# Linear attention with group normalisation: query weights' low half on GpSimd, a new order of loading and of the first image

### Which function is being tuned?

```python
def _gn(v, G=32, eps=1e-5):                      # group normalisation
    g = v.reshape(B_, G, C_ // G, H_, W_)
    m = jnp.mean(g, axis=(2, 3, 4), keepdims=True)
    s = jnp.var(g, axis=(2, 3, 4), keepdims=True)
    return ((g - m) / jnp.sqrt(s + eps)).reshape(v.shape)

def _L0_conv_ref(x, w_qkv, w_proj, bn_gamma, bn_beta, bn_mean, bn_var):
    xf = x.reshape(B, C, N)
    qkv = jnp.einsum('oc,bcn->bon', w_qkv, xf).reshape(B, C, 3, N).transpose(0, 3, 1, 2)
    q, k, v = jax.nn.relu(qkv[..., 0]), jax.nn.relu(qkv[..., 1]), qkv[..., 2]
    v = jnp.concatenate([v, ones], axis=-1)
    kv = jnp.einsum('bnc,bnv->bcv', k, v)
    out = jnp.einsum('bnc,bcv->bnv', q, kv)
    out = (out[..., :-1] / (out[..., -1:] + EPS)).transpose(0, 2, 1)
    y = jnp.einsum('oc,bcn->bon', w_proj, out)
    scale = bn_gamma / jnp.sqrt(bn_var + BN_EPS)
    return ((y - bn_mean[:, None]) * scale[:, None] + bn_beta[:, None]).reshape(B, C, H, W)

x = x + _L0_conv_ref(_gn(x), w_qkv, w_proj, bn_gamma, bn_beta, bn_mean, bn_var)
```

### Which lines change?

Loading: the qkv weights come in three parts, the keys' part first, then the eight chunks of the first image, then the projection's weights (before, from ScalarE's queue at the start), the values' and the queries' parts, and four more chunks; chunks 12 to 15 follow in slots 0 to 3. Beginning: the weights' scales are taken for keys and queries apart, the latter in slot 1, the constants in slots 3 and 4, and a maximum over partitions goes through a TensorE transpose and a VectorE maximum in place of a GpSimd all-reduce. Up to chunk 15 ScalarE computes the high half from x itself, with a scale and a shift, beside GpSimd's normalisation; later chunks are cast as before. Chunk 0 is normalised and split in two halves, with keys released by each. The bias is added from slot 10 on, up to two chunks in a slot, and not in the slots at an image's end. Image end: the queries' scales come straight from the PSUM bank, the low half of the queries' weights moves from VectorE to GpSimd (a product and a subtraction, with xn as scratch), and the product is computed behind the queries of its half slot.

```diff
+    FIRST = 3 * NCH // 2
+    EARLY = 2 * NCH
...
+    BIASES = NCH + 2
+    bias_at = {}
+    for slot in range(BIASES, NC + 4):
+        due = sum(len(chunks) for chunks in bias_at.values())
+        if slot % NCH not in (0, NCH - 1):
+            bias_at[slot] = range(due, min(due + 2, slot - 1, NC))
...
+        def split_count(g, i=1):
+            return 1 + i if g == 0 else g + 2
...
-            sp.dma_start(w3[:, :, :], wqkv_d).then_inc(s_w3, 16)
-            for g in range(LEAD):
+            sp.dma_start(w3[:, :, part(1)], wqkv_d[:, :, part(1)]).then_inc(s_wk, 16)
+            for g in range(NCH):
+                load(g)
+            sp.dma_start(wp[:, :, :], wproj_d).then_inc(s_wp, 16)
+            sp.dma_start(w3[:, :, part(2)], wqkv_d[:, :, part(2)]).then_inc(s_wv, 16)
+            sp.dma_start(w3[:, :, part(0)], wqkv_d[:, :, part(0)]).then_inc(s_wq, 16)
+            for g in range(NCH, FIRST):
                 load(g)
...
-                if i == 0 and s + LEAD < NC:
+                if i == 0 and FIRST + s < EARLY:
+                    load(FIRST + s)
+                if i == 0 and EARLY <= s + LEAD < NC:
                     load(s + LEAD)
...
-            pool.wait_ge(s_rrm, 1)
-            nc.gpsimd.partition_all_reduce(rall[:, :], rrm[:, :], P, bass.bass_isa.ReduceOp.max
-                                           ).then_inc(s_rall, 1)
...
-            def normalise(g):
+            def normalise(g, at=slice(0, CH)):
                 b = g // NCH
                 pool.wait_ge(s_norm, b + 1)
                 if g:
-                    pool.wait_ge(s_xlo, g)
-                for h in range(H):
-                    nc.gpsimd.tensor_scalar(xn[:, h, :], xs[:, g % XR, h, :], gneg[:, b % 2, h:h + 1],
+                    pool.wait_ge(s_xlo, split_count(g - 1))
+                if b and g % NCH == 2:
+                    pool.wait_ge(s_wqlo, H * b)
+                for h in range(H):
+                    nc.gpsimd.tensor_scalar(xn[:, h, at], xs[:, g % XR, h, at], gneg[:, b % 2, h:h + 1],
                                             grstd[:, b % 2, h:h + 1], ALU.add, ALU.mult).then_inc(s_xn, 1)
...
-            def split_lo(g):
-                pool.wait_ge(s_xhi, g + 1)
-                nc.gpsimd.tensor_tensor(xsp[:, g % SR, 1], xn[:, :, :], xsp[:, g % SR, 0], ALU.subtract
-                                        ).then_inc(s_xlo, 1)
-
-            for g in range(NC):
+            def split_lo(g, i=1, at=slice(0, CH)):
+                pool.wait_ge(s_xn, H * split_count(g, i))
+                pool.wait_ge(s_xhi, split_count(g, i))
+                nc.gpsimd.tensor_tensor(xsp[:, g % SR, 1, :, at], xn[:, :, at], xsp[:, g % SR, 0, :, at],
+                                        ALU.subtract).then_inc(s_xlo, 1)
+
+            def queries_weights(b):
+                g = NCH * (b + 1) + 1
+                product = xn[:, 0, :].rearrange("p (h c) -> p h c", h=H)
+                pool.wait_ge(s_ksr, b + 1)
+                pool.wait_ge(s_xlo, split_count(min(g, NC - 1)))
+                for h in range(H):
+                    nc.gpsimd.tensor_scalar(product[:, h, :], wnq[:, h, :], ksr[:, h:h + 1], None, ALU.mult
+                                            ).then_inc(s_wqf, 1)
+                for h in range(H):
+                    pool.wait_ge(s_wqf, H * b + h + 1)
+                    pool.wait_ge(s_wqhi, H * b + h + 1)
+                    nc.gpsimd.tensor_tensor(bx[:, 1, 1, :, h, :], product[:, h, :].rearrange("p (i c) -> p i c", i=H),
+                                            bx[:, 1, 0, :, h, :], ALU.subtract).then_inc(s_wqlo, 1)
+
+            for i in range(2):
+                half = slice(i * CH // 2, (i + 1) * CH // 2)
+                normalise(0, half)
+                split_lo(0, i, half)
+            for g in range(1, NC):
                 normalise(g)
                 split_lo(g)
+                if g % NCH == 1 and g > 1:
+                    queries_weights(g // NCH - 1)
+            queries_weights(B - 1)
...
-            act.dma_start(wp[:, :, :], wproj_d).then_inc(s_wp, 16)
...
-            def split_hi(g):
-                act.wait_ge(s_xn, H * (g + 1))
+            def split_hi(g, i=1, at=slice(0, CH)):
+                b = g // NCH
+                act.wait_ge(s_norm, b + 1)
                 if g >= SR:
                     act.wait_ge(s_q, 2 * (g - SR + 1))
+                for h in range(H):
+                    last = A.activation(xsp[:, g % SR, 0, h, at], xs[:, g % XR, h, at], ACT.Identity,
+                                        bias=gshift[:, b % 2, h:h + 1], scale=grstd[:, b % 2, h:h + 1])
+                last.then_inc(s_xhi, 1)
+
+            def cast_hi(g):
+                act.wait_ge(s_xn, H * split_count(g))
+                act.wait_ge(s_q, 2 * (g - SR + 1))
                 A.copy(xsp[:, g % SR, 0], xn[:, :, :]).then_inc(s_xhi, 1)
...
-            split_hi(0)
+            for i in range(2):
+                split_hi(0, i, slice(i * CH // 2, (i + 1) * CH // 2))
...
-                        split_hi(s + 1)
+                        if s + 1 < EARLY:
+                            split_hi(s + 1)
+                        else:
+                            cast_hi(s + 1)
...
-                    if i == 1 and 0 <= s - 2 < NC:
-                        if s == 2:
+                    if i == 1:
+                        if s == BIASES:
                             act.wait_ge(s_consts, 1)
-                        add_bias(s - 2)
+                        for g in bias_at.get(s, ()):
+                            add_bias(g)
...
-            def weights_scale():
-
...
+            def keys_scale():
+                dve.wait_ge(s_wk, 16)
+                V.tensor_reduce(rmax[:, 1, :], w3[:, :, C:2 * C], AX, ALU.max, apply_absolute_value=True
+                                ).then_inc(s_wmax, 1)
+                dve.wait_ge(s_wmax, 1)
+                V.tensor_scalar_max(rmax[:, 1, :], rmax[:, 1, :], TINY).then_inc(s_wmax, 1)
+                dve.wait_ge(s_wmax, 2)
+                V.reciprocal(rinv[:, 1, :], rmax[:, 1, :]).then_inc(s_wmax, 1)
+                dve.wait_ge(s_wmax, 3)
+                for h in range(H):
+                    V.tensor_scalar(wnk[:, h, :], w3[:, h, C:2 * C], rinv[:, 1, h:h + 1], None, ALU.mult
+                                    ).then_inc(s_wabs, 1)
+
+            def queries_scale():
+                dve.wait_ge(s_wq, 16)
+                V.tensor_reduce(rmax[:, 0, :], w3[:, :, 0:C], AX, ALU.max, apply_absolute_value=True
+                                ).then_inc(s_qmax, 1)
+                dve.wait_ge(s_qmax, 1)
+                V.tensor_scalar_max(rmax[:, 0, :], rmax[:, 0, :], TINY).then_inc(s_qmax, 1)
+                dve.wait_ge(s_qmax, 2)
+                V.reciprocal(rinv[:, 0, :], rmax[:, 0, :]).then_inc(s_qmax, 1)
+                V.tensor_tensor(rr[:, :], rmax[:, 0, :], rmax[:, 1, :], ALU.mult).then_inc(s_qmax, 1)
+                dve.wait_ge(s_qmax, 4)
+                V.tensor_reduce(rrm[:, :], rr[:, :], AX, ALU.max).then_inc(s_qmax, 1)
+                dve.wait_ge(s_qmax, 5)
+                V.tensor_copy(wide[:, :], rrm[:, 0:1].to_broadcast([P, P])).then_inc(s_rrm, 1)
+                for h in range(H):
+                    V.tensor_scalar(wnq[:, h, :], w3[:, h, 0:C], rinv[:, 0, h:h + 1], None, ALU.mult
+                                    ).then_inc(s_wabs, 1)
...
+
+            def attention_scales():
                 dve.wait_ge(s_rall, 1)
+                step(V.tensor_reduce(rall[:, :], ps[:, 6, 0:P], AX, ALU.max))
                 step(V.tensor_scalar_max(rallc[:, :], rall[:, :], TINY))
                 step(V.reciprocal(rallinv[:, :], rallc[:, :]))
-                step(V.tensor_scalar(rho[:, :], rr[:, :], rallinv[:, 0:1], KAPPA * SPLIT, ALU.mult, ALU.mult))
+                step(V.tensor_scalar(rho[:, :], rr[:, :], rallinv[:, 0:1], KAPPA, ALU.mult, ALU.mult))
...
+                    step(V.tensor_tensor(gshift[:, b % 2, :], gneg[:, b % 2, :], grstd[:, b % 2, :], ALU.mult))
...
-                dve.wait_ge(s_ksum, 2 * b + 1)
+                if b:
+                    dve.wait_ge(s_wqlo, H * b)
+                V.scalar_tensor_tensor(ksr[:, :], ps[:, 0:H, P], TINY, rho[:, :], ALU.max, ALU.mult
+                                       ).then_inc(s_ksr, 1)
+                dve.wait_ge(s_ksum, b + 1)
                 V.reciprocal(rks[:, :], ksum[:, :]).then_inc(s_rks, 1)
-                V.tensor_tensor(ksr[:, :], ksum[:, :], rho[:, :], ALU.mult).then_inc(s_ksum, 1)
...
-
-            def queries_weights(b):
-                for h in range(H):
-                    dve.wait_ge(s_wqhi, H * b + h + 1)
-                    V.scalar_tensor_tensor(bx[:, 1, 1, :, h, :], wnq[:, h, :].rearrange("p (i c) -> p i c", i=H),
-                                           ksr[:, h:h + 1], bx[:, 1, 0, :, h, :],
-                                           ALU.mult, ALU.subtract).then_inc(s_wqlo, 1)
...
-            between = list(weights_scale())
```

(77 more changed lines are left out.)

### What did one profiled run look like?

One profiled execution on the slowest core, in us unless ns is written; L12 is line 12 of the kernel. 1 busy time (PEld: TensorE's weight loads), 2 busy tenths in 40 slices (PEclk: granted clock), 3 DMA queues, 4 the chain that ended last, 5 costly groups with the idle time before them and its releaser, 6 DMA issues.

```text
span 1422.1 us, 29272 instructions
## 1 busy us (share of the span) xinstructions
PE 1377.9 (97%) x10964; PEld 1071.7 (75%) x10964; DVE 992.0 (70%) x2242; ACT 885.9 (62%) x2278; POOL 473.3 (33%) x391
## 2 busy tenths in 40 slices
PE   3889999999999999999999999999999999999998
PEld 2778777777777777777777777777777777777764
DVE  5557867677686776867677686776867677675476
ACT  2456666656666666666656666666666656666664
POOL 2553333324333333333324333333333324333100
PEclk9999999999999999999999999999999999999999
DMA  6788998989999898998989888998998989876678
GB/s 207 148 175 182 208 204 198 211 199 204 205 200 214 192 222 194 207 209 195 213 199 212 202 195 213 185 228 195 208 211 193 213 195 218 197 161 146 139 169 202
DMA packets 637181, 279.80 MB, mean 197 GB/s; under 512 B 570992, under 2 KB 571248, under 8 KB 637040
## 3 DMA queue, kind: packets, MB, share of 16 engines
q1 hardware_dynamic: 635680, 277.66, 87.8%
q10 hardware_dynamic: 1360, 0.27, 0.1%
HBM read 68.16 MB, written 67.11 MB: 95 GB/s over the span
## 4 chain that ended last, share of the span: by engine, by line
PE 86%; ACT 1%; DVE 1%; issue 0%; ACTq 0%; DVEq 0%
PE ps L700 7%; PE ps L702 7%; PE ps L701 7%; PE ps L717 7%; PE ps L719 7%; PE ps L718 7%; PE ps L682 7%; PE ps L683 7%; PE ps L684 7%; PE ps L663 7%; PE ps L665 7%; PE ps L664 7%; PE ps L732 0%; PE ps L733 0%; PE ps L734 0%; ACT ps L349 0%
## 5 line engine op out<-in xcount | busy, mean ns | idle before, releaser
L305 POOL TENSOR_TENSOR xsp<-xn,xsp 128x1024 f16<-128x1024 f32 x128 | 272.1, 2126 | 719.2 <-ACT xsp L333 719.2
L358 ACT ACTIVATE late<-ps,rden 128x256 f16<-128x256 f32 x512 | 214.5, 470 | 258.1 <-DVE rden L547 258.1
L539 DVE SCALAR_TENSOR_TENSOR klo<-ps,khi 128x512 f16<-128x512 f32 x256 | 177.0, 691 | 245.7 <-ACT khi L339 245.3
L663 PE MATMUL ps<-wkh,xsp 128*128 128x256 f16 x1024 | 280.5, 274 | 12.1 <-POOL xsp L305 12.1
L682 PE MATMUL ps<-xt,khi 128*128 128x258 f16 x1024 | 280.8, 274 | 8.0 <-DVE klo L539 5.7
L684 PE MATMUL ps<-xt,klo 128*128 128x258 f16 x1024 | 281.8, 275 | 0.0
L700 PE MATMUL ps<-by,xsp 128*128 128x256 f16 x1024 | 278.8, 272 | 2.7 <-DVE late L553 2.7
L664 PE MATMUL ps<-wkl,xsp 128*128 128x256 f16 x1024 | 280.5, 274 | 0.0
L665 PE MATMUL ps<-wkh,xsp 128*128 128x256 f16 x1024 | 280.4, 274 | 0.0
L683 PE MATMUL ps<-xt,khi 128*128 128x256 f16 x1024 | 279.7, 273 | 0.0
L702 PE MATMUL ps<-by,xsp 128*128 128x256 f16 x1024 | 279.1, 273 | 0.0
(11 more groups left out here) (101 smaller groups left out, 1808.9 us busy)
## 6 DMA issues: line engine op xcount, KB each, us to landing
xs<-in_x SPq DMA_DIRECT2D x128, 512.0 KB, 4.5
out<-xs SPq DMA_DIRECT2D x127, 512.0 KB, 3.2
xt<-xsp SPq DMA_TRANSPOSE x128, 4.9
late<-late SPq DMA_TRANSPOSE x120, 4.6
late<-in_L_conv_w_qkv SPq DMA_DIRECT2D x1, 768.0 KB, 5.3
out<-xs SPq DMA_DIRECT2D x2, 256.0 KB, 3.0
late<-in_L_conv_w_proj ACTq DMA_DIRECT2D x1, 256.0 KB, 5.5
by<-bx SPq DMA_TRANSPOSE x16, 4.9
```

The lines of the kernel that those rows point to most:

```text
L663: T.matmul(k_out, x_hi[:, h, at], wkh[:, h, :], start=(h == 0), stop=False)
```

### How fast was the old version?

| | before |
|---|---|
| time, median of 3 runs | 1423.56 us (1423.41 to 1424.61) |
| the profiled execution's own time | 1423.89 us |
| its span | 1422.1 us |
| busy: TensorE, VectorE, ScalarE, GpSimd | 1377.9, 992.0, 885.9, 473.3 us |
| DMA from 10 to 20 us | 383 GB/s |
| transposing DMA of a chunk, from issue to landing (median) | 4.9 us |

### What was expected?

The prediction took TensorE as the limit between 100 and 1350 us, with savings only before 100 us and in the tail: -4 - 6 - 1 = -11 us, giving 1412.5 us, between 1406.5 and 1418.5.

### Did it help?

Run time stayed within half a per cent, down by 0.36%.

| | after |
|---|---|
| time, median of 6 runs | 1419.02 us (1418.94 to 1419.39); before, beside it, 1424.09 |
| ratio to before | 0.9964, 95% interval 0.9954 to 0.9973 |
| span of the profiled execution (its own time 1418.94 us) | 1417.2 us |
| busy: TensorE, VectorE, ScalarE, GpSimd | 1375.7, 973.7, 886.4, 517.1 us |

The kernel is 0.36% faster, 5.1 us; 11 us were forecast, and the time lies just above the range.

What follows compares the result with a forecast made beforehand.

Steps and rivals of the forecast that it cites:

- First keys: Before 100 us: statistics end at about 17.3 us, keys come 6 us earlier, the first transposed chunk keeps about 2: -4 us.
- Filling: 30 to 100 us: TensorE's idle time and slow clock, about 12 us together, should come down to 6: -6 us.
- Between 100 and 1350 us almost nothing: TensorE, busy 1249.24 of 1250 us, is the limit there, so an eased image end can return almost nothing.
- Tail: End of the kernel: the product's 1.6 us wait for the last outputs goes behind the queries, about -1 us.
- The rival, GpSimd delaying the next chunk at image ends: GpSimd's stop for the sums costs 1 us at each of 15 image ends, about 1427 us; 0.05 for slower.
- The eased image end: Image ends between 100 and 1350 us: easing them can return almost nothing, as TensorE has no idle time there.

### Why was the forecast wrong in its size?

**The outcome.** The kernel became 5 us faster (1424.1 to 1419.0 us) because the new beginning saves about 9 us up to 100 us into the span, of which 3.9 us are given back between 100 and 170 us: there ScalarE, with two biases in a slot and two activations for a high half, falls behind TensorE. The ledger of TensorE's matmuls against the forecast's 11 us: the beginning gave 1.0 us less, the stretch from 100 to 1340 us cost 3.5 where nothing was forecast, and the tail came out 1.6 us worse. With one bias a slot the changed kernel took 1415.4 us, with the high half cast from chunk 12 on 1416.9 us, with both 1413.9 us, near the 1412.5 forecast.

**First keys, -4 us forecast.** The number is right, in part by luck. The keys were to come 6 us earlier, of which the transposed chunk was to keep 2. They came 4.8 us earlier (25.06 us in place of 29.90), as the statistics ended at 18.1 us, where 17.3 was forecast, and normalising and splitting the first half took GpSimd 2.3 us in place of about 1.9; and the transposed chunk, for which the first sums wait, kept 1. The sums start 3.8 us earlier.

**Filling, -6 us forecast.** This is TensorE's lost time up to 100 us. About right: counted from the starts of TensorE's matmuls, some 5 us more were won from the first sums to 100 us, and the granted clock of that stretch went from 0.95 to 1.00, with no stall of over 2 us left behind the first sums (before, three: 3.8, 2.2 and 2.4 us lost). Which of the beginning's edits brought how much was not tried.

**"Between 100 and 1350 us almost nothing."** This is the step that failed. It read the trace of before, where TensorE is busy 1249.24 of 1250 us, as if the stretch could only give nothing; it can also lose. The sum had no term for ScalarE: neither for the bias, moved from one chunk in a slot to two in slots 10 to 14 (a slot is one chunk's turn), nor for the high half's two activations (1.52 us against the cast's 1.05). Both stand in the loop from the queries' rectification to the keys' low half, which in slot 11 ran at 10.3 us a slot, where TensorE needs 7.7, and 10.2 from slot 12 on. Pairs alone do not make ScalarE late: they come again from slot 17 on, now with the cast, and between 170 and 1340 us TensorE loses no more than before (25.7 and 26.1 us).

**Tail, -1 us forecast.** Wrong, +0.6 us. The wait of the last image's product was to go behind the queries; it stayed at 1.5 us (1.6 before), although the product now stands behind them, because the last bias pair delayed the outputs' finishing ahead of it. With one bias a slot that wait was 0.3 us, and the tail lost 1.8 us less.

**The rival, GpSimd delaying the next chunk at image ends.** It did not come: TensorE is busy 1170.00 of 1170 us between 170 and 1340 us.

**The eased image end, "almost nothing".** Right against the kernel before, wrong as a judgement of the edit. With the old image end put back alone (scales from SBUF, low half on VectorE, product ahead of the queries) the changed kernel is 7 us slower (1426.0 us), about 5.5 of them in short stalls at twelve image ends. In the kernel before, the bank of the sums came free just as TensorE wanted it, so its trace showed no wait and no slack either; the change adds 0.2 us for the shift at every image (the forecast counted it once) and lets GpSimd's subtraction start 0.06 us later. By the two traces that is why the old image end costs 0.43 us at nearly each of the twelve. What pays for it is the scale that is read from PSUM, 0.15 us in place of 1.53: with that line alone, and the rest of the image end as before, the kernel took 1418.7 us.

That the old scale, a small VectorE product, ends only with a subtraction of GpSimd follows a rule of the Trainium skill, page "SBUF — State Buffer", section "Who interferes with whom": a VectorE instruction with two inputs in SBUF contends with a GpSimd instruction that reads SBUF, and one with at most one such input, outside its two-port modes, does not. The traces agree: 1.53 us with both inputs in SBUF, 0.15 us with one of them in PSUM, under the same subtraction of GpSimd.

Open stays why the second image's end, at about 158 us, still loses about 1 us in the changed kernel, as it did before (0.8 us); with one bias a slot and the cast from chunk 12 on it was 0.5 us. The cause was not looked for.

### What carries over to other kernels?

An engine that is busy all the time in a trace says that nothing waits, not that there is slack: look how long before its need each release comes, and count a step added to a repeated chain once per repetition. Work moved out of one stage has to be costed where it lands: two operations paired ahead of a loop's step cost more than the same two spread where the loop has no time to spare, and an engine busy for 63% of the span can be the late one. Where a small operation ends only with another engine's, reading one operand from PSUM can take it off the path, as it did here.

### What did the runs show of the hardware?

A VectorE product of 128x2 elements took 1.53 us under a GpSimd subtraction, and 0.15 us with one operand from PSUM. The denominators' first operation, of 128x2 elements too, took 1.49 us under a subtraction and 0.23 without. A wait in the tail was followed by a lower granted clock: with the image end put back, TensorE waited 2.8 us for the product and then worked for some 3 us at starts 0.21 us apart in place of 0.107, the lower of its two levels (1.2 and 2.4 GHz), a granted clock of 0.89 in the 10 us around it. With the scales alone from the bank the same wait was followed by the same starts; with 1.5 us of waiting in the changed kernel they stayed 0.11 us apart.
